# One scan slot per TensorE loop turn, new step orders, and 64-row products in pairs on the two row halves

**Trace summary.** One profiled execution on the slowest core, in us unless ns is written; L12 is line 12 of the kernel. 1 busy time (PEld: TensorE's weight loads), 2 busy tenths in 40 slices (PEclk: granted clock), 3 DMA queues, 4 the chain that ended last, 5 costly groups with the idle time before them and its releaser, 6 DMA issues. The chain is left out here.

```text
span 1805.6 us, 67800 instructions
## 1 busy us (share of the span) xinstructions
PE 1389.9 (77%) x29360; PEld 1067.3 (59%) x29360; DVE 1036.6 (57%) x2850; ACT 533.0 (30%) x1005; POOL 131.6 (7%) x97
## 2 busy tenths in 40 slices
PE   3666777777677677777677677756899999999995
PEld 2235666666656666666566566643466676676664
DVE  4136565565565565565565565636446686686665
ACT  1224243333332333333333333201233232322221
POOL 7200000000000000000000000004220211110000
PEclk8676576666685776677666767755599999999998
DMA  4121000000000000000000000023100100100000
GB/s 100 25 69 27 13 13 12 15 12 14 11 12 12 13 12 13 12 12 15 10 12 15 11 12 15 8 58 94 35 18 10 35 28 9 35 9 1 9 10 18
DMA packets 55762, 38.96 MB, mean 22 GB/s; under 512 B 8377, under 2 KB 54778, under 8 KB 55482
## 3 DMA queue, kind: packets, MB, share of 16 engines
q1 hardware_dynamic: 53914, 32.25, 6.5%
q0 software_dynamic: 1568, 2.36, 0.5%
HBM read 21.72 MB, written 12.88 MB: 19 GB/s over the span
## 5 line engine op out<-in xcount | busy, mean ns | idle before, releaser
L1427 PEld LDWEIGHTS out_bank<-up,Z 128*128 128x128 f32 x1024 | 169.2, 190 | 28.6 <-issue 27.4
L1427 PE MATMUL out_bank<-up,Z 128*128 128x192 f32 x1024 | 176.8, 326 | 1.3 <-DVE acc L1661 1.3
L1501 ACT ACTIVATE Z<-out_bank 128x512 f32<-128x512 f32 x128 | 75.5, 597 | 246.3 <-PE out_bank L1415 246.2
L1414 PE MATMUL out_bank<-H2TA,downA 128*128 128x512 f32 x256 | 134.0, 605 | 0.1
L1415 PE MATMUL out_bank<-H2TB,downB 65*128 65x512 f32 x256 | 132.4, 598 | 0.0
L584 PE MATMUL scan_psum<-WqkvA,hA 128*128 128x384 f32 (+1 forms) x128 | 67.0, 620 | 75.5 <-issue 54.3
L871 DVE TENSOR_TENSOR G1T<-scan_psum,dg 128x768 f32<-128x768 f32 x32 | 30.6, 958 | 158.1 <-PE scan_psum L628 158.1
L1661 DVE SCALAR_TENSOR_TENSOR acc<-out_bank,gates,acc 128x192 f32<-128x192 f32 x224 | 80.9, 412 | 69.5 <-PE out_bank L1427 66.4
L736 ACT ACTIVATE G2bd<-G2v,own_quarter 128x192 f32<-128x192 f32 x128 | 47.7, 443 | 187.6 <-DVE G2v L1001 187.6
L647 PE MATMUL scan_psum<-M1T,G1v 32*64 32x32 f32 x3072 | 74.9, 238 | 32.3 <-issue 32.2
L647 PE MATMUL scan_psum<-QT,W1s 32*64 32x32 f32 x3072 | 70.9, 237 | 35.5 <-ACT G1v L736 29.7
(11 more groups left out here) (251 smaller groups left out, 2876.7 us busy)
## 6 DMA issues: line engine op xcount, KB each, us to landing
q<-Qs SPq DMA_DIRECT2D x32, 96.0 KB, 2.2
attn<-scan_out SPq DMA_DIRECT2D x32, 96.0 KB, 2.4
O<-attn SPq DMA_DIRECT2D x8, 384.0 KB, 3.5
Qr<-q SPq DMA_DIRECT2D x8, 384.0 KB, 4.2
out<-acc SPq DMA_DIRECT2D x8, 384.0 KB, 2.5
hA<-hT SPq DMA_DIRECT2D x34, 64.0 KB, 1.7
hT<-HA SPq DMA_DIRECT2D x8, 256.0 KB, 2.3
ghA<-hT SPq DMA_DIRECT2D x8, 256.0 KB, 2.9
```

What stands on the lines that cost most here:

```text
L1414: nc.tensor.matmul(o, downA[:, w], H2TA[x.par][:], start=True, stop=False)
L1427: q = nc.tensor.matmul(o, Z[:, c % 4, j * P:(j + 1) * P], up[:, c, :], start=(d == 0), stop=(d == 1))
L1501: nc.scalar.activation(Z[:, c % 4, :], z_bank(c)[:, :], ACT.Gelu).then_inc(act_done, 1)
```

**Timings so far.**

| what | us |
|---|---|
| time, median of 3 (lowest, highest) | 1819.94 (1807.62, 1822.84) |
| the profiled execution's own time, its span | 1807.58, 1805.6 |
| TensorE products busy over the span | 1389.9 (77%) |
| VectorE, ScalarE busy over the span | 1036.6 (57%), 533.0 (30%) |
| scan, 600 to 900 us: TensorE, VectorE, ScalarE busy; granted clock | 217.27, 173.18, 99.88; 0.68 |
| the same stretch: TensorE products idle on "issue" | 51.7 (19.1 + 8.8 + 7.1 + 6.3 + 5.9 + 4.2 + 0.3) |
| output stage, 1400 to 1600 us: TensorE, VectorE, ScalarE busy; granted clock | 198.98, 141.82, 58.76; 1.00 |

**Task.**

```python
def step(carry, xs):                       # scan over 16 mini-batches, per image and head
    W1s, b1s, W2s, b2s = carry
    XQm, XKm, XVm, etam = xs
    X1 = XKm
    Z1 = X1 @ W1s + b1s
    X2 = gelu_tanh(Z1)
    Z2 = X2 @ W2s + b2s
    gZ2 = ln_l2_bwd(Z2, XVm - XKm, lnw, lnb)
    gZ1 = gZ2 @ jnp.swapaxes(W2s, -1, -2) * gelu_bwd(Z1)
    Attn1 = tril * (XQm @ jnp.swapaxes(X1, -1, -2))
    b1_bar = b1s - eta_tril @ gZ1
    Z1_bar = XQm @ W1s - etam * Attn1 @ gZ1 + b1_bar
    X2_bar = gelu_tanh(Z1_bar)
    Attn2 = tril * (X2_bar @ jnp.swapaxes(X2, -1, -2))
    b2_bar = b2s - eta_tril @ gZ2
    Z2_bar = X2_bar @ W2s - etam * Attn2 @ gZ2 + b2_bar
    W1_last = W1s - jnp.swapaxes(last_eta * X1, -1, -2) @ gZ1     # b1, W2, b2 alike
    out = XQm + layer_norm(Z2_bar, lnw, lnb)
...
out = gelu_tanh(hidden_states @ Wg) * layer_norm(out, post_norm_weight, post_norm_bias)
return out @ Wo
...
# the layer after it, per token: two of 8 experts by softmax of logits
z = _gelu(jnp.einsum('bsh,ehd->bsed', x, down_w) + down_b)          # 192 -> 256, every expert
expert_out = jnp.einsum('bsed,edh->bseh', z, up_w)                  # 256 -> 192
return _layer_norm(x + jnp.einsum('bseh,bse->bsh', expert_out, sparse), gamma, beta)
```

**Change tried.** TensorE's loop holds one slot and turns 32 times behind two slots that stand outside; the other engines keep a body of two slots. All engines now run the last two slots in full. For TensorE to find its operands at one address in every slot, many tiles exist once, and the state W1, W2 and the tiles X2T and G2 are moved between copies by DMA in every slot. The orders of all three engines' steps and some banks are new; m1 works on keys and queries that were made ready one slot earlier, and K_quad and G2bd are made from copies. `head_slot` puts the start of the loop on a boundary of an instruction block.

In the output stage the 64 lower rows of the tokens are kept on both halves of the partitions, so that products with 64 rows of two PSUM banks stand on rows 0 to 63 and 64 to 127 and follow each other; two VectorE copies a group make the second half, and biases move from a row of ones to ScalarE's bias operand.

```diff
+def one_by_one(nc, eng, body):
+    for c in range(2):
+        body(Slot(0, c))
+    with nc.Fori(0, NU, engines=bass.OrderedEngineSet([eng.engine]), head_slot={eng.engine: 0}) as i:
+        body(Slot(i, 2, 1))
...
 def slots(eng, body):
-    with eng.Fori(0, (NU - 2) // 2) as i:
+    with eng.Fori(0, NU // 2) as i:
         body(Slot(i, 2))
         body(Slot(i, 3))
-    for c in range(NU, NSLOT):
-        body(Slot(0, c))
...
-PE_JOBS = ["projB", "W2T", "gx", "z2", "G1tr", "z1b", "w1", "X2tr", "projA", "m1", "attn", "z2b", "w2", "m2", "b2s", "z1"]
+PE_JOBS = ["W2T", "w2", "gx", "z2", "G1tr", "z1b", "X2tr", "w1", "projA", "attn", "m1", "projB", "m2", "b2s", "z2b", "z1"]
...
+DVE_STEPS = ["x", "GT", "w", "arg", "G1T", "z0f", "z1f", "W2u", "var", ROOT[0], ROOT[1], ROOT[2], "b1s", ROOT[3], "q",
+             ROOT[4], ROOT[5], ROOT[6], ROOT[7], "xb", ROOT[8], "b1l", ROOT[9], ROOT[10], "W1u", "QT", ROOT[11], "dg", "xh",
+             "M2T", "u", "g", "M1T", "lrr", "p", "KT", "s2", "qx", "s1", "b1u", "g1", "o0", "g2", "o1", "G2", "o2", "b2u"]
...
+                    if s.back:
+                        sp.wait_ge(dve_done, dve_at(s, "W2u"))
+                        sp.dma_start(W2_held[s.b][:], W2_new[:]).then_inc(W2_kept, 16)
+                        sp.wait_ge(dve_done, dve_at(s, "W1u"))
+                        sp.dma_start(W1_old[:], W1_held[1 - s.b][:]).then_inc(W1_back, 16)
+                        sp.dma_start(W1_held[s.b][:], W1_new[:]).then_inc(W1_kept, 16)
...
+                    if s.front:
+                        sp.wait_ge(pe_done, pe_at(s, "attn"))
+                        sp.dma_start(X2T_kept[:], X2T[:]).then_inc(X2T_copied, 16)
                     if s.back:
+                        sp.wait_ge(pe_done, pe_at(s, "z2b"))
+                        sp.dma_start(W2_old[:], W2_held[1 - s.b][:]).then_inc(W2_back, 16)
+                    if s.front:
                         sp.wait_ge(dve_done, dve_at(s, "o2"))
+                        sp.dma_start(G2_kept[:], G2[s.f][:]).then_inc(G2_copied, 16)
...
                 pe.wait_ge(state_made, N_STATE)
-                slots(pe, body)
+                one_by_one(nc, pe, body)
...
-                def z(x, c):
-                    prev = c - 2 if c >= 2 else c - 2 + EC
-                    pe.wait_ge(act_done, x.at(MACT, f"z{prev}", 0 if c >= 2 else 1))
-                    o, w = z_bank(c)[:, :], slice(c * P, (c + 1) * P)
-                    nc.tensor.matmul(o, downA[:, w], H2TA[x.par][:], start=True, stop=False)
-                    nc.tensor.matmul(o, downB[:, w], H2TB[x.par][:], start=False, stop=True).then_inc(pe_filled, 1)
+                def z(x, e):
+                    for c in (2 * e, 2 * e + 1):
+                        prev = c - 2 if c >= 2 else c - 2 + EC
+                        pe.wait_ge(act_done, x.at(MACT, f"z{prev}", 0 if c >= 2 else 1))
+                        nc.tensor.matmul(z_bank(c)[:, :], downA[:, c * P:(c + 1) * P], H2TA[x.par][:], start=True, stop=False)
+
+                    for c in (2 * e, 2 * e + 1):
+                        rows = slice((c % 2) * WB, (c % 2 + 1) * WB)
+                        nc.tensor.matmul(z_bank(c)[:, :], downB[rows, e * P:(e + 1) * P], H2TB[x.par][rows, :],
+                                         start=False, stop=True).then_inc(pe_filled, 1)
...
+                    own(s, f"h_norm{GU - 1}")
+                    step(V.tensor_copy(h2[s.par][:, :, W:], h2[s.par][:, :, P:W]))
...
+                    own(s, "bias")
+                    step(V.tensor_copy(normed[:, :, W:], normed[:, :, P:W]))
```

More of the change, by code:

```diff
@@ new lines @@
+BANKS = {"gx": (0, 1),
+         "z1b": (0, 1, 2, 3),
+         "w2": (2, 3),
+         "z1": (0, 1, 2, 3),
+         "W2T": (4, 5),
+         "X2tr": (4, 5),
+         "G1tr": (4, 5),
+         "z2b": (4, 5),
+         "m2": (6,),
+         "b2s": (6,),
+         "m1": (5,),
+         "z2": (6, 7),
+         "w1": (6, 7),
+         "attn": (6, 7),
+         "projA": (0,),
+         "projB": (1,)}
+READER = {"gx": ("dve", "G1T"),
+         "z1b": ("dve", "xb"),
+         "w2": ("dve", "W2u"),
+         "z1": ("dve", "x"),
+         "W2T": ("act", "W2Te"),
+         "X2tr": ("act", "X2e"),
+         "G1tr": ("act", "G1e"),
+         "z2b": ("dve", "o1"),
+         "m2": ("dve", "b2u"),
+         "b2s": ("dve", "b2u"),
+         "m1": ("dve", "M1T"),
+         "z2": ("dve", "z1f"),
+         "w1": ("dve", "W1u"),
+         "attn": ("dve", "M2T"),
+         "projA": ("act", "Te"),
+         "projB": ("act", "Qb1")}
@@ L403, in scan_constants @@
     b2s = two("b2s", [P, HD])
-    W1s = two("W1s", [P, HF])
+    W1_old, W1_new, W1_held = sb("W1_old", [P, HF]), sb("W1_new", [P, HF]), two("W1_held", [P, HF])
     WqkvA, WqkvB = sb("WqkvA", [P, 3 * W]), sb("WqkvB", [WB + 1, 3 * W])
@@ L412, in scan_constants, with __init__ @@
              (WqkvA[:], A["Wqkv"][0:P, :]), (WqkvB[0:WB, :], A["Wqkv"][P:W, :])]
[L413 to L416, removed]
+    for b in range(BH):
+        loads.append((W1_new[b * D:(b + 1) * D, :], A["W1"]))
+    return {"tensors": (block_mask, own_tril, own_tril4, own_half, own_quarter, tok, recip, lnw, lnb, w2_small, b1_small, b2s, W1_old, W1_new, W1_held, WqkvA, WqkvB),
             "loads": loads, "loaded": ctx.enter_context(nc.semaphore("consts_loaded"))}
 class Slot:
-    def __init__(self, i, c):
-        self.i, self.c = i, c
+    def __init__(self, i, c, each_time=2):
+        self.i, self.c, self.each_time = i, c, each_time
         known = isinstance(i, int)
@@ L432, in at @@
         const = each * (self.c - back) + k
-        return const if isinstance(self.i, int) else self.i * (2 * each) + const
+        return const if isinstance(self.i, int) else self.i * (self.each_time * each) + const
     def row(self, first):
@@ L499, in scan, with waits, need @@
         dve_at = lambda s, name, back=0: at(s, "dve", name, back)
+        def waits(eng):
+            reached = {}
+            def need(s, engine, name, back=0):
+                place = len(STEPS[engine]) * (s.c - back) + STEPS[engine].index(name) + 1
+                key = (isinstance(s.i, int), s.c, engine)
+                if s.c >= back and place > reached.get(key, 0):
+                    reached[key] = place
+                    eng.wait_ge(done[engine], at(s, engine, name, back))
+            return need
         def part(eng, s, engine, present, do, name):
@@ L535, in _, with load_h @@
             def _(sp):
-                def load_h(row, par):
-                    sp.dma_start(hA[par][:], hT[row, 0:P, :].rearrange("u f k -> (u f) k")).then_inc(h_loaded[par], 16)
-                    sp.dma_start(hB[par][0:WB, :], hT[row, P:W, :].rearrange("u f k -> (u f) k")).then_inc(h_loaded[par], 16)
+                def load_h(row):
+                    sp.dma_start(hA[:], hT[row, 0:P, :].rearrange("u f k -> (u f) k")).then_inc(h_loaded, 16)
+                    sp.dma_start(hB[0:WB, :], hT[row, P:W, :].rearrange("u f k -> (u f) k")).then_inc(h_loaded, 16)
                 for par in range(2):
                     sp.sem_inc(out_stored[par], 16)
-                load_h(slice(0, 1), 0)
-                load_h(slice(1, 2), 1)
+                for moved in (W1_kept, W1_back, W2_kept, W2_back):
+                    sp.sem_inc(moved, 16)
+                load_h(slice(0, 1))
+                sp.wait_ge(state_made, N_STATE)
                 def body(s):
@@ L559, in _ @@
                 for par in range(2):
-                    sp.wait_ge(q_stored[par], 16 * (NU // 2))
+                    sp.wait_ge(q_stored[par], 16 * (NSLOT // 2))
                     sp.wait_ge(out_stored[par], 16 * (NU // 2 + 1))
-                    sp.wait_ge(h_loaded[par], 32 * (NU // 2 + 1))
+                sp.wait_ge(h_loaded, 32 * (NSLOT + 1))
+                for moved in (W1_kept, W1_back, W2_kept, W2_back):
+                    sp.wait_ge(moved, 16 * (NU + 1))
+                for copied in (X2T_copied, G2_copied):
+                    sp.wait_ge(copied, 16 * (NU + 1))
             @block.tensor
@@ L569, in begin @@
                     for (engine, name), back in earlier_readers(job):
-                        if (engine, name) != ("dve", "b2u") or job != "b2s":
+                        if (engine, name) != ("dve", "b2u") or job not in ("b2s", "b1m"):
                             need[engine].append((name, back))
@@ L711, in body @@
                 def body(s):
-                    run(s, s.prep, projB, "projB")
                     run(s, s.front, W2T_, "W2T")
+                    run(s, s.back, w2, "w2")
                     run(s, s.back, gx, "gx")
@@ L717, in body @@
                     run(s, s.back, z1b, "z1b")
+                    run(s, s.front, X2tr, "X2tr")
                     run(s, s.back, w1, "w1")
-                    run(s, s.front, X2tr, "X2tr")
                     run(s, s.prep, projA, "projA")
-                    run(s, s.prep, m1, "m1")
                     run(s, s.back, attn_, "attn")
```

(157 more changed lines are left out.)

334 lines of the change are left out of this document (168 added, 166 removed).

**Estimate beforehand.** TensorE was taken to bound both stages, idling on instruction fetch and waits in the scan and limiting the output stage: 1819.9 - 70 (scan) + 10 (last slots) - 45 (output stage) = 1715 us, 8 in 10 between 1640 and 1800.

**After the run.** New time over old: 0.7519, so faster.

The new kernel takes 1366.18 us (median of 4, 1363.93 to 1370.06) beside 1819.73 us for the kernel before: a ratio of 0.7519, 95% interval 0.7481 to 0.7558.

The account below looks back on a forecast made before the run.

Parts of the forecast that it names:

- two full last slots: End of the scan: the last two slots, now run in full, give back about 10 us.
- a little less fetching idle inside the slot: Scan, TensorE: less waiting for instructions, counted with the removed waits in 2.2 us less a slot, 70 us over 32.
- The removed waits: Scan: m1 works on keys of the slot before, so its two waits go, 1.8 us a slot.
- The block boundary: Scan loop's return: expected to take back most of the 1.9 us a slot that returning every slot adds.
- the return's price: Scan loop: a return cost 3.80 us once in two slots; returning every slot adds 1.9 us a slot.
- The strongest way to the other side: Scan: returns and delayed fetching cost 125 us, drain 10, against gains of 58 and 45; near 1852 us; slower by over 1%: 0.09.
- 27 to 55 us: Output stage, 64 experts: overlapping 64-row products save 0.43 to 0.86 us an expert, 27 to 55 us in all.
- The 6 to 12 us for gate and projection: Output stage: gate and residual products add about 6 to 12 us to the experts' saving.
- only in their inner passes: Output stage: a lone 64-row pair, two passes each, may overlap only its inner passes, saving 0.43 us an expert against 0.86.

**Why the forecast was wrong.**

The direction was right; the size was not. The forecast took 2.2 us off a scan slot, 70 us in all, added 10 us for two full last slots, and took 45 us off the output stage.

**The main cause of the 453.6 us is that TensorE's loop body, one slot that by count lies in seven instruction blocks, stays on the chip and is not fetched again.** The instruction queue moved 25 packets instead of 251, and one packet in the last 31 turns of the loop. With the body doubled and all else kept, the queue moved 257 and the kernel took 1696.35 us instead of 1366.18; with the same body begun at place 128 of a block, so that by count it lay over eight, 160 packets and 1608.08 us; begun at place 16, 25 packets and 1369.52 us. (An instruction block is what one packet brings, 4.11 MB / 251 or 16.4 KB; a place is the position of one instruction in it.) Of the whole gain 330 us thus hang on the body that stays (1696.35 - 1366.18), and 242 of these on its place in memory alone.

A slot of TensorE, each column from a stretch of 200 or 300 us of the scan scaled to one slot:

| us a slot | before | body doubled | begun at place 128 | new |
|---|---|---|---|---|
| busy in products | 24.44 | 23.05 | 21.76 | 17.55 |
| idle on issue | 5.8 | 7.0 | 5.9 | 0.03 |
| other idle time, most of it waits on other engines | 3.5 | 2.0 | 1.3 | 2.8 |
| slot | 33.7 | 32.0 | 29.0 | 20.4 |
| granted clock | 0.68 | 0.72 | 0.77 | 0.99 |

- *The step that failed: "with a little less fetching idle inside the slot I estimate 2.2 us less a slot".* The reading of issue as instructions not yet fetched was right, but it was taken for granted that a shorter loop would go on fetching, with one return a slot instead of half a one. It was never asked whether the body could stay. A slot came out 13.3 us shorter, not 2.2. Of these, 11.6 us belong to the body that stays (32.0 us a slot with the body doubled, 20.4 with the single one): 6.9 us of issue and 5.5 us in the products themselves, less 0.8 us of new waits.
- *The clock was not in the sum at all.* With the new orders the products of a slot are busy 17.55 us at a granted clock of 0.99, 21.76 at 0.77 and 23.05 at 0.72; the kernel before had 24.44 at 0.68. TensorE idles 2.8 of 20.4 us where it idled 9.3 of 33.7. In the two runs that fetch again the clock fell back with unchanged orders, so this part of the gain, nearly half of the 11.6 us, follows from the end of the fetching and its gaps and not from the orders.
- *The removed waits were real and small.* The forecast took 1.8 us off a slot for two waits. While the loop still fetched, the idle time other than issue went from 3.5 to 2.0 us a slot with the new orders, near that; all of the new scan but the staying body was worth 61 us (1757.17 with the new output stage alone, 1696.35 with the new scan in a doubled body as well). The forecast gave the scan 60 us (70 less 10), but that the two agree is luck: it was meant for another loop, and here issue rose by 1.2 us a slot and the products fell by 1.4.
- *Two smaller terms came out otherwise too.* The block boundary was to take most of the return's price back; with the doubled body, begun on the boundary, a return cost 5.28 us where the kernel before paid 3.80. The two last slots, now full, were charged 10 us; two full slots of the new kernel take 40.8 us, and the two partial ones of the kernel before took 54.0 (1152.7 to 1206.7 us of its trace).
- *The strongest way to the other side did not happen.* It charged 3.8 us for every return and 2 us more for fetching behind the copies. The copies raise the DMA share in the scan from 0.04 to 0.31, but there is no fetching left for them to delay, and the return shows 0.16 us.
- *The output stage was sized at 45 us and gave 59 in the traces*; with the new output stage behind the old scan the whole time fell by 66.8 us. For the experts 27 to 55 us were named and about 36 came (64 x 0.57: four first-layer products took 2.87 us instead of 3.44). The 6 to 12 us for gate and projection were too few: a group's projection with residual went from 7.3 to 4.0 us and its gate from 4.2 to 2.7, 38 us over 8 groups. The step that failed there was to count only the overlap. The old order changed between 128-row and 64-row products after each product, and a 192-column product took 0.52 us there where one in an unbroken row of 128-row products takes 0.32; the new order groups them. That the changes cost the time was run for the experts' products alone; for gate and projection it is inferred from the rows below. Some of this came back as new waits, 8.8 us on VectorE for the banks of the second layer (1.3 before).

These are the first four products of a projection in the kernel before (start, us, line, shapes, records):

```profile
1488.36 0.57 PE L1403 MATMUL out_bank<-WoA,oTA 128*128 128x192 f32 x2
1488.86 0.59 PE L1404 MATMUL out_bank<-WoB,oTB 64*128 64x192 f32 x2
1489.38 0.49 PE L1406 MATMUL out_bank<-ident_sb,ghA 128*128 128x128 f32 x2
1489.80 0.43 PE L1407 MATMUL out_bank<-ident_sb,ghB 64*128 64x64 f32 x2
```

and the eight that answer to two such units in the new kernel:

```profile
1017.78 0.90 PE L1525 MATMUL out_bank<-WoA,oTA 128*128 128x192 f32 x4
1018.51 0.61 PE L1527 MATMUL out_bank<-ident_sb,ghA 128*128 128x128 f32 x4
1019.05 0.59 PE L1529 MATMUL out_bank<-WoB,oTB 64*128 64x192 f32 x4
1019.48 0.33 PE L1532 MATMUL out_bank<-ident_sb,ghB 64*128 64x64 f32 x4
```

What stays open: how much the new orders are worth in a loop that stays. There VectorE is busy 187.10 of 200 us and probably sets the slot, and the old order was not run in that state.

**What to carry to other kernels.**

Where a loop of many small products shows TensorE idle on issue, and the instruction queue's packets grow with the number of turns, count the body's instructions and the blocks that it touches before touching the order: shortening the body until it stays, and placing its head, was worth 330 of 454 us here, and paid for SBUF copies by DMA that give every turn the same addresses. Price the clock as well as the gaps: here a TensorE that idled 9.3 of 33.7 us was granted 0.68 of its clock, and 0.99 when it idled 2.8 of 20.4. Put 64-row products next to each other on the two row halves, several in a row; a lone one between full products took 1.05 us here, one with 65 rows 0.86.

**What the runs showed of the hardware.**

- A TensorE loop whose turn shows about 1,684 products and weight loads in the trace ((8248 + 8246) records in 9.79 turns; with the waits it is about 1,720 to 1,755 instructions by count) ran the last 31 of its 32 turns with one packet or none in all on the instruction queue when it began at place 0 or 16 of a block, and fetched about 4.4 packets a turn when it began at place 128. The Trainium skill, "Runtime: NRT & Kernel Launch", section "Instruction fetch mechanics", gives blocks of 16 KiB with 256 instructions, and the 4.11 MB in 251 packets agree (16.4 KB each). By that size the body touches seven blocks from place 0 or 16 and eight from place 128. The same section of the Trainium skill says that "Prefetch is purely sequential", without a cache's reuse; the trace disagrees, with one packet in 31 turns of seven blocks each. That section of the Trainium skill also calls the cost of crossing a block mostly hidden; the trace disagrees here too, for the kernel before idled 5.8 us a slot on issue, of which only 1.9 (half of 3.80) at the loop's return. Why eight blocks did not stay no run here shows.
- Two products of 64 rows and 512 columns on the two row halves, four passes, took 1.06 us where one full product takes 0.86: they overlap nearly in full, not only in their inner passes, which would have been three passes of 0.43 us, 1.29.
- Each change between 128-row and 64-row products cost about 0.17 us. This is an estimate: four first-layer products with four such changes took 4.11 us and with 65 rows, without a change, 3.44, and it takes a 64-row product by itself to be as long as a full one. The Trainium skill, "TensorEngine Tiling (Array Packing)", section "Tiling Modes", says that changing the tiling mode drains TensorE; the longer times agree with that, and 0.17 us would be its price here, though the trace shows no drain as such.
